# A GroupNorm and 3x3 convolution in Winograd form: fine outer weights behind pair B's first rows, and 32 transposes ahead of the first product

### What is the reference?

```python
def reference(x, weight):            # x: 32 x 256 x 64 x 64 f32, weight: 256 x 256 x 3 x 3
    g = x.reshape(32, 32, 8, 64, 64)                 # 32 groups of 8 channels
    m = mean(g, axis=(2, 3, 4)); s = var(g, axis=(2, 3, 4))
    v = ((g - m) / sqrt(s + 1e-5)).reshape(x.shape)
    return x + conv3x3(v, weight, pad=1)             # by FFT in the original
```

### Which lines change?

In the first unit, the two negated copies of the outer weights move on ScalarE from before the `middle` copies to behind the split of pair B's rows; on the queue, the fine add of pair B's rows (`add_item(1)`) goes ahead of the two adds of the outer weights. On TensorE, 32 transposes of the identity into a bank that is overwritten later stand between the turning of the weights and the first product, behind a wait for the first image's gain.

```diff
@@ GpSimd
             for k in range(2):
                 add_weights(k + 1, u_lo[:, 2 + k, :], fours[k], u_added[k])
+            add_item(1)
             for l in range(2):
                 add_weights(3 + l, ue_lo[:, l, 0:2, :],
                             wT[2 * l].rearrange("p (b n) -> p b n", b=KW)[:, 0:3:2, :], outer_added[l])
-            add_item(1)
             add_item(2)
@@ ScalarE
             for l in range(2):
-                high_weights(ue_hi[:, l, 0:2, :], outer_taps[l], 1.0)
-                minus_weights(ue_lo[:, l, 0:2, :], outer_taps[l])
-            for l in range(2):
                 nc.scalar.activation(middle[:, l, :], wT[2 * l][:, TAP:2 * TAP], ACT.Copy,
                                      scale=0.5).then_inc(middle_ready, 1)
+            high_weights(ue_hi[:, 0, 0:2, :], outer_taps[0], 1.0)
+            high_weights(ue_hi[:, 1, 0:2, :], outer_taps[1], 1.0)
             minus_high(0, B)
             high(0, B)
+
+            for l in range(2):
+                minus_weights(ue_lo[:, l, 0:2, :], outer_taps[l])
             image(0, 0)
@@ TensorE
             pe.wait_ge(wt_ready, 9)
+
+            pe.wait_ge(gain_ready, 1)
+            for n in range(32):
+                nc.tensor.transpose(prod[:, 5, 0:P], ident[:, :], ident[:, :])
             image(0, first=True)
```

### What did one profiled run look like?

How to read it: one execution, slowest core, us unless ns; L and a number is a source line. 1 busy time by engine, 2 the same in 40 slices (tenths; PEclk the granted TensorE clock), 3 DMA queues, 4 the chain that set the end, 5 groups by cost and what they waited for, 6 DMA issues and landing times.

```text
span 2723.8 us, 39216 instructions
## 1 busy us (share of the span) xinstructions
PE 2673.3 (98%) x15396; PEld 1510.4 (55%) x15396; DVE 2553.1 (94%) x2740; ACT 2131.7 (78%) x1875; POOL 225.5 (8%) x272
## 2 busy tenths in 40 slices
PE   3999999999999999999999999999999999999999
PEld 2555555555555555555555555555555555555555
DVE  8899999999999999999999999999999999999997
ACT  7887787777877877877778778778777787787773
POOL 1100000000000000000000000000000000000000
PEclk7999999999999999999999999999999999999999
DMA  5775675665765766756756657667566566576653
GB/s 155 154 178 138 148 174 127 158 171 116 172 165 121 177 143 142 175 128 155 173 115 172 166 120 177 146 140 173 131 154 172 116 170 166 119 177 147 138 116 93
DMA packets 75055, 406.96 MB, mean 149 GB/s; under 512 B 8304, under 2 KB 8816, under 8 KB 41968
## 3 DMA queue, kind: packets, MB, share of 16 engines
q0 software_dynamic: 37840, 135.55, 37.4%
q1 hardware_dynamic: 37152, 270.81, 26.5%
HBM read 136.58 MB, written 134.22 MB: 99 GB/s over the span
## 4 chain that ended last, share of the span: by engine, by line
PE 95%; ACT 1%; DVE 0%; issue 0%; DVEq 0%; ACTq 0%
PE prod L492 71%; PE prod L505 24%; ACT xn L282 0%; ACT xn L266 0%; ACT v_hi L303 0%; DVE xbuf L770 0%; DVE xbuf L762 0%; DVE sumdiff L718 0%; DVE item L641 0%; DVE item L637 0%; DVE diff L698 0%; ACT v_lo L299 0%; ACT first L310 0%; DVE sumdiff L717 0%; DVEq L42 0%
## 5 line engine op out<-in xcount | busy, mean ns | idle before, releaser
L492 PE MATMUL prod<-v_hi,u_hi 128*128 128x504 f16 (+1 forms) x3072 | 1168.2, 380 | 29.2 <-DVE v_lo L669 25.4
L492 PE MATMUL prod<-v_lo,u_hi 128*128 128x504 f16 (+1 forms) x3072 | 1168.2, 380 | 0.0
L492 PE MATMUL prod<-v_hi,u_lo 128*128 128x504 f16 (+1 forms) x3072 | 1168.0, 380 | 0.0
L299 ACT ACTIVATE v_lo<-item 128x2048 f16<-128x2048 f32 x255 | 486.7, 1909 | 310.2 <-DVE item L644 188.4
L505 PE MATMUL prod<-v_hi,ue_hi 128*128 128x256 f16 x2048 | 558.2, 273 | 2.9 <-ACT first L324 1.9
L505 PE MATMUL prod<-v_lo,ue_hi 128*128 128x256 f16 x2048 | 558.2, 273 | 0.0
L505 PE MATMUL prod<-v_hi,ue_lo 128*128 128x256 f16 x2048 | 558.2, 273 | 0.0
L492 PEld LDWEIGHTS prod<-v_hi,u_hi 128*128 128x128 f16 x3072 | 301.3, 98 | 387.1 <-issue 31.7
L492 PEld LDWEIGHTS prod<-v_hi,u_lo 128*128 128x128 f16 x3072 | 301.5, 98 | 364.0 <-issue 2.2
L492 PEld LDWEIGHTS prod<-v_lo,u_hi 128*128 128x128 f16 x3072 | 301.4, 98 | 356.7 <-issue 1.6
L303 ACT ACTIVATE v_hi<-item 128x2048 f16<-128x2048 f32 x255 | 484.0, 1898 | 0.0
(11 more groups left out here) (112 smaller groups left out, 2315.8 us busy)
## 6 DMA issues: line engine op xcount, KB each, us to landing
xbuf<-in_x_dram SPq DMA_DIRECT2D x128, 1024.0 KB, 6.7
out_dram<-xbuf SPq DMA_DIRECT2D x128, 1024.0 KB, 4.3
v_lo<-item POOLq DMA_DIRECT2D x255, 512.0 KB, 6.2
xbuf<-in_L_conv_weight_dram SPq DMA_DIRECT2D x1, 1152.0 KB, 5.2
item<-in_L_conv_weight_dram SPq DMA_DIRECT2D x1, 1152.0 KB, 7.6
ue_lo<-xbuf POOLq DMA_DIRECT2D x2, 256.0 KB, 4.4
u_lo<-v_lo POOLq DMA_DIRECT2D x1, 384.0 KB, 5.0
u_lo<-sumdiff POOLq DMA_DIRECT2D x1, 384.0 KB, 6.8
```

The lines of the kernel that those rows point to most:

```text
L299: nc.scalar.activation(v_lo[:, k, :], item[:, k % 2, :], ACT.Copy, scale=-1.0).then_inc(nhi_ready, 1)
L492: ins = nc.tensor.matmul(bank[:, :, o0:o1], w[:, 2 * k + b, col:col + P], v[:, ci, :, b, o0 + kw - 1:o1 + kw - 1], start=(n == 0), stop=(n ...
```

### How fast was the old version?

| what | value |
|---|---|
| median of 3 runs | 2727.24 us (2726.78 to 2727.78) |
| profiled execution | 2725.61 us, its span 2723.8 us |
| busy share of TensorE, VectorE, ScalarE | 98%, 94%, 78% |
| all of TensorE's waits after 40 us | 25.4 us (first product), 3.8 (pair B), 1.0 and 1.9 (end points of the first unit) |
| first product; last one of pair A starts | 42.83 us; 61.09 us |
| pair B's rows ready in f32 | 53.09 us |
| granted TensorE clock, 36 to 42.8 and 46 to 48 us | 0.50 |

### Did it help?

New time over old: 1.0015, so close to no change.

The changed kernel took 2730.22 us (median of 22 runs, 2730.08 to 2731.80) where the one before took 2726.31 us beside it (22 runs, 2725.33 to 2727.78): a ratio of 1.0015, 95% interval 1.0008 to 1.0022, or 3.9 us more. The profiled execution took 2730.22 us, its span 2728.4 us against 2723.8 us before.

A forecast was written before the change was run, and what follows sets the result against it. TensorE, 98% busy, was taken to bound the kernel, with only the start, through its last wait there, able to move the end. Sum: 2727.2 + 4.2 (chain) + 1.6 (clock) + 0 (transposes) = 2733.0 us, range 2729.0 to 2736.0.

The forecast's parts named there:

- the main step: ScalarE's first copy out of pair A waits for the second outer add, landing near 65.7 us: chain +4.2 us.
- a term for a lost clock: At the end points, TensorE's gain becomes idle time, some long enough to lose the clock; running back up counted +1.6 us.
- The prediction's way to a faster kernel: Outer adds land with little delay, copy stays at 61.5, earlier pair B removes 1.9 and 1.0 us waits: 2724.5 us; faster 0.06.
- the last wait: TensorE's 1.9 us wait for kept results at the end points' outer product, its last place of waiting in the first half image.
- as forecast, at zero: Transposes warm the clock for the first products, buying 1 to 1.3 us of pair A, all ahead of the same wait: 0.
- A chain without slack: Fine outer weights land, ScalarE copies pair A at 61.51, VectorE resumes at 72.17, busy until ScalarE gets rows at 82.86 us.

### Why was the prediction right, and where it was not?

The prediction was 2733.0 us, between 2729.0 and 2736.0, and the kernel took 2730.22 us. The time lies in the range and the main step is right, but the sum was 2.8 us too high: 1.6 us is a term for a lost clock that cost nothing, 0.9 us is the start of the sum (2727.2 us, the median of three runs, where 22 runs gave 2726.31 us), and 0.3 us is the main step (4.2 us forecast, 3.9 us measured). The ratio of 1.0015 also falls in the class within 0.2%, which was given 0.42, and not in slower, which was given 0.52.

**The cause was named.** The prediction said that the earlier pair B would be bought with a later landing of the outer weights' fine halves, for which ScalarE's first copy out of pair A waits. That is the main cause of the 3.9 us: with the new order of copies and adds alone, without the transposes, the kernel lost 4.05 us; with the transposes alone it lost nothing (2726.31 against 2726.37 us); and with the whole change but ScalarE's first two copies sent to a buffer that needn't wait, it took 2727.32 us, and the chain of ScalarE and VectorE behind the copy was back within 0.22 us of the kernel before. In the changed kernel ScalarE stands idle 4.35 us ahead of that copy instead of 1.33 us, and the copy starts at 66.14 instead of 61.51 us.

**The size of that step held.** It was put at +4.2 us; the trace shows +4.63 us, of which 0.52 us is the later start of that execution, so 4.1 us. The landing of pair B's fine add was put near 61.6 us and TensorE went on at 61.81 us; the landing of the second outer add was put near 65.7 us and the copy behind it started at 66.14 us, again with the 0.52 us in both. In round numbers pair B's first product came 4.0 us earlier and the copy 4.1 us later, counted alike. The outer weights' copies on ScalarE moved back together with their adds, and no run tells how much of the 4.1 us either would cost alone. The prediction's way to a faster kernel, outer adds that land with little delay, did not come about (its sum, 2727.2 less 1.9 and 1.0 us, is 2724.3 and not 2724.5 us).

**The term for the clock was wrong.** The prediction added 1.6 us for a clock lost in TensorE's new idle time. The clock was lost as described: after a wait of 5.57 us the granted clock was 0.50, 1.2 GHz, from 86 to 90 us. It cost nothing. The chain was 4.63 us late ahead of that stretch (VectorE at 76.80 instead of 72.17 us) and 4.63 us late behind it (TensorE's last wait ends at 137.24 instead of 132.61 us). With the two copies freed, the clock still fell to 0.50 behind a shorter gap (82 to 84 us), and the span was 2724.0 us, close to that before the change (2723.8 us).

**Why it cost nothing: the last wait was misplaced.** The prediction took TensorE's 1.9 us wait for kept results as one of the first half image's end points, and said that TensorE never waits after that half; the table of waits made ahead of it places it there too. The trace has the waits of 0.97 and 1.94 us in the second half image, at 127.88 and 132.61 us before the change. The chain of ScalarE and VectorE runs on from 82.86 to there, so the copy's delay still reached the end, but TensorE has some 2.9 us of slack up to there (0.97 + 1.94). Of that the changed kernel used 0.31 us (the first of the two waits is 0.66 us now). Looking up the starts of those two waits would have removed the term.

**The transposes came out as forecast, at zero.** Alone they let pair A end 1.3 us earlier, counted from where the first image's shift is ready, as the 1 to 1.3 us of the prediction had it; pair B still started at 65.26 us (65.29 before), behind a wait for its fine half of 4.47 instead of 3.82 us. In the whole change the granted clock was 0.94 from 40 to 42 us and again 0.50 from 44 to 46 us; TensorE had stood idle for 2.09 us between the transposes and the first product, which started at 43.36 us.

**"A chain without slack" was half true.** Later, it moves the end one for one. Earlier, it does not: with only the copies freed in the kernel before, the chain came 1.08 us earlier and ScalarE then waited 1.34 us for TensorE, with 2726.17 us against 2726.37 us. Pair B's late start is thus a second path, some 0.5 us shorter than the chain (in the kernel before, TensorE's end point product is done at 85.31 us and ScalarE copies it at 85.82 us). The change shortened this path by lengthening the other, which already set the end.

### What carries over to other kernels?

Before an add is moved ahead in a queue, list who waits for each of those that it passes, and follow each to the engine that sets the end: here the two passed adds landed some 4 us later, and the end moved with them. A wait in a summary has a place in time; look up its start before saying what lies ahead of it and how much slack the bounding engine has there. Where two paths are nearly equal, find out which one sets the end: shortening the other at its cost can only lose, and shortening it alone brings no more than the difference between the two, some 0.5 us here.

### What did the runs show of the hardware?

The wait of 1.94 us in the second half image was followed by a drop of the granted clock in two of the six profiled kernels, those with the new order alone and with the transposes alone, and not in the other four. Busy time by stretch with the transposes alone:

```profile
134.00:136.00 2.00, 2.00 (x12) 1.43 (x10) 1.97 (x4) 1.45 (x1) 0.00 (x0) 0.50 0.00 0
```

and in the kernel before, with the same wait ahead of it:

```profile
134.00:136.00 2.00, 2.00 (x20) 1.80 (x19) 1.98 (x3) 1.31 (x1) 0.00 (x0) 1.00 0.02 2
```

TensorE issued 12 products instead of 20 in the same two microseconds. The profiled execution with the transposes alone had its last wait 0.13 us ahead of the kernel before and a span 1.5 us longer (2725.3 against 2723.8 us). The two profiled executions with the drop took 1.3 and 1.8 us more than the shortest one of their kernel, the four without it 0.1 to 1.0 us more. The executions with ScalarE's two copies freed fall in two groups about 1.7 us apart, which is of that size; that this has the same cause was not shown, since no execution of the upper group was profiled. It fits that the mean granted clock of the kernel before was 0.993 in all seven of its 33 executions from 2727.3 us up and 0.994 in the other 26. The Trainium skill, "TensorE: Matmul & The Clock Gate", Part 1, states that the number of slow products at the start varies from run to run of one kernel. No run here shows that, as each kernel was profiled once; the two rows above are of two kernels and far behind the start, and show that the same wait of 1.94 us was followed by either clock.
